# Two loop levels of a transformer-block kernel written out as a straight program on one Trainium2 core

## What was changed

`windows` becomes one Python loop over windows 1 to 31 and `periods` one over the 8 batches, with constant arguments everywhere. Three conditions that told "the last pair" by `i` being a constant now compare `i` with its last value. The order of the instructions on each engine is as before; the register arithmetic, the branches and the register copies go, and each engine's program grows by the copies of the loop bodies.

```diff
--- before.py
+++ after.py
@@ -272,15 +272,8 @@
         def windows(eng, step):
 
 
-            def pair(i, more):
-                with eng.Fori(1, NT - 1) as t:
-                    step(i, t, i * NT + t)
-                step(i, NT - 1, i * NT + (NT - 1))
-                if more:
-                    step(i + 1, 0, i * NT + NT)
-            with eng.Fori(0, PAIRS - 1) as i:
-                pair(i, True)
-            pair(PAIRS - 1, False)
+            for it in range(1, PAIRS * NT):
+                step(it // NT, it % NT, it)
 
         def is_window(t, n):
             return isinstance(t, int) and t == n
@@ -314,10 +307,8 @@
 
         def periods(eng, batch):
 
-            batch(0, True, False)
-            with eng.Fori(1, B - 1) as b:
-                batch(b, False, False)
-            batch(B - 1, False, True)
+            for b in range(B):
+                batch(b, b == 0, b == B - 1)
 
         block = ctx.enter_context(nc.Block())
 
@@ -544,7 +535,7 @@
                     if prev:
                         store(w, s, *before, it - 1)
 
-                if is_window(t, NT - 1) and not isinstance(i, int):
+                if is_window(t, NT - 1) and i < PAIRS - 1:
                     for w in S:
                         sp.wait_ge(w["s_ln0"], it * 3 + 3)
                         sp.nop(nofuse=True)
@@ -1469,7 +1460,7 @@
             dve.wait_ge(s_xs_in, 64)
 
             def window(i, t, it):
-                ahead = not (is_window(t, NT - 1) and isinstance(i, int))
+                ahead = not (is_window(t, NT - 1) and i == PAIRS - 1)
                 turn(0, t, it)
                 if is_window(t, NT - 1) and ahead:
                     dve.wait_ge(s_xs0_in, i * 64 + 128)
@@ -1670,7 +1661,7 @@
 
             def window(i, t, it):
                 turn(0, t, it)
-                turn(1, t, it, ahead=not (is_window(t, NT - 1) and isinstance(i, int)))
+                turn(1, t, it, ahead=not (is_window(t, NT - 1) and i == PAIRS - 1))
             windows(gp, window)
             for name in "DC":
                 blk(name, Y, 1, NT - 1, PAIRS * NT - 1)
```

## The program it belongs to

```python
# attention block, 16 heads of 16, for each of 8 batches
alignment = einsum('bhqd,bhkd->bhqk', inner, outer) / scale
attn = softmax(alignment) * aperture * expression
attn = attn / (attn.sum(-1) + 1e-8)
converged = einsum('bhqk,bhkd->bhqd', attn, v)        # rotated, then @ Wout
# second block, 2 layers, windows of 128 positions
q, k, v = split(shift_token(x) @ wqkv); q, k = rotary(l2norm(q)), rotary(l2norm(k))
x = x + local_attention(q, k, v) @ wo                # a window sees itself and the one before
a, g = split(layernorm(shift_token(x)) @ w1 + b1)
x = x + (a * gelu(g)) @ w2 + b2
```

## Baseline

| | us |
|---|---|
| runs | 5584.57, 5596.64, 5597.72 |
| median of the runs | 5596.64 |
| the profiled execution | 5589.1 |
| its span, first to last instruction | 5587.3 |
| PE busy | 5159.0 (92%) |
| DVE busy | 4149.6 (74%) |
| ACT busy | 2768.1 (50%) |
| POOL busy | 1136.2 (20%) |

### Its profile

The page is one execution under the profiler, slowest core; times in us unless marked ns, Lnnn a source line. Parts: engine busy times, 40 slices in busy tenths (PEclk is TensorE's granted clock), DMA queues, the critical chain, the costliest instruction groups (busy, mean ns, idle before and its releaser), DMA issues.

```text
span 5587.3 us, 93191 instructions
## 1 busy us (share of the span) xinstructions
PE 5159.0 (92%) x29772; PEld 3087.8 (55%) x29772; DVE 4149.6 (74%) x10975; ACT 2768.1 (50%) x5457; POOL 1136.2 (20%) x1469
## 2 busy tenths in 40 slices
PE   4899898999989997999999999999999999999998
PEld 1233333333333334777776777777767777777776
DVE  4787777787777784777777777776777777777776
ACT  0555555555555564444444444444444544445444
POOL 2202021111112001222222222222222222222221
PEclk7999999999999999999999999999999999999999
DMA  4422233322233221000000000000000000000000
GB/s 108 105 48 56 40 62 45 63 50 46 51 54 61 39 39 33 11 7 7 9 8 28 7 11 7 6 11 28 7 11 6 7 9 26 11 9 8 7 8 6
DMA packets 165077, 160.91 MB, mean 29 GB/s; under 512 B 26228, under 2 KB 157128, under 8 KB 164560
## 3 DMA queue, kind: packets, MB, share of 16 engines
q1 hardware_dynamic: 164688, 156.42, 13.2%
HBM read 111.48 MB, written 44.09 MB: 28 GB/s over the span
## 4 chain that ended last, share of the span: by engine, by line
PE 73%; DVE 16%; issue 6%; SPq 1%; POOL 1%; DMA 1%; ACT 0%; DVEq 0%; POOLq 0%; ACTq 0%
PE psum L875 13%; PE psum L807 9%; PE psum L637 8%; PE psum L667 7%; PE psum L655 6%; PE psum L782 6%; DVE mx L1153 5%; PE psum L846 4%; PE psum L855 4%; PE psum L838 4%; PE psum L830 3%; PE psum L819 2%; DVE big_s L1349 2%; DVE big_s L1364 1%; PE psum L627 1%
## 5 line engine op out<-in xcount | busy, mean ns | idle before, releaser
L1153 DVE TENSOR_REDUCE mx<-psum 128x1 f32<-128x512 f32 x2048 | 1322.6, 687 | 405.8 <-PE psum L637 395.6
L938 ACT ACTIVATE pr<-psum 128x1024 f32<-128x1024 f32 x1024 | 1021.2, 1023 | 868.4 <-PE psum L655 860.4
L637 PE MATMUL psum<-stack 96*128 96x512 bf16 x2048 | 748.7, 396 | 170.2 <-DVE mx L1153 101.9
L995 ACT ACTIVATE big_s<-big_s,mxl_s 128x256 f32<-128x256 f32 x1024 | 507.5, 496 | 654.3 <-DVE mxl_s L1357 654.3
L875 PE MATMUL psum<-hlT_s,w_sb 128*128 128x128 f32 (+1 forms) x6144 | 786.5, 281 | 24.3 <-DVE hlT_s L1394 22.0
L875 PEld LDWEIGHTS psum<-hlT_s,w_sb 128*128 128x128 f32 (+1 forms) x6144 | 692.5, 179 | 158.0 <-ACT hlT_s L1010 55.3
L807 PE MATMUL psum<-wqkv_sb,uT_s 128*128 128x512 f32 x1536 | 747.8, 610 | 1.0 <-DVE uT_s L1310 1.0
L637 PEld LDWEIGHTS psum<-stack 96*128 96x128 bf16 x2048 | 199.4, 97 | 886.3 <-DVE mx L1153 381.7
L655 PE MATMUL psum<-stack 99*128 99x512 bf16 x2048 | 627.9, 389 | 31.4 <-issue 25.7
L667 PE MATMUL psum<-pr,vg 128*32 128x512 f32 x4096 | 564.6, 624 | 0.4 <-ACT pr L938 0.4
L830 PE MATMUL psum<-kT_s,qz_s 128*128 128x256 f32 x2048 | 516.8, 391 | 0.0
(11 more groups left out here) (165 smaller groups left out, 6565.1 us busy)
## 6 DMA issues: line engine op xcount, KB each, us to landing
stack<-parts_d SPq DMA_DIRECT2D x384, 128.0 KB, 5.8
parts_d<-parts SPq DMA_DIRECT2D x64, 384.0 KB, 2.6
hn<-in_x SPq DMA_DIRECT2D x8, 1024.0 KB, 8.1
xr<-in_x SPq DMA_DIRECT2D x8, 1024.0 KB, 5.5
x_d<-xr SPq DMA_DIRECT2D x8, 1024.0 KB, 8.7
tab<-tab_d SPq DMA_DIRECT2D x32, 256.0 KB, 2.6
mask_s<-in_mask SPq DMA_DIRECT2D x64, 128.0 KB, 2.2
out_x<-o_s SPq DMA_DIRECT2D x64, 128.0 KB, 1.7
```

Source lines behind the costliest of these rows:

```text
L637: pe.matmul(psum[:, to, :], stack[0:KS, g % 2, 0, u % 2, h, a * P:(a + 1) * P], stack[0:KS, g % 2, 1, kh, h, :], start=True, stop=True).th ...
L938: act.activation(pr[:, e % 2, 2 * pair:2 * pair + 2, :], psum[:, 2 * pair:2 * pair + 2, :], ACT.Exp, scale=DH ** -0.5).then_inc(s_exp, 1)
L995: ins = act.activation(w["big"][:, h, :], w["big"][:, h, :], ACT.Exp, bias=w["mx"][:, h:h + 1], accum_out=w["z"][:, h:h + 1])
L1153: dve.tensor_reduce(mx[:, u % 2, m, kh:kh + 1], psum[:, src, :], AX.X, ALU.max).then_inc(s_max, 1)
```

## Forecast, written ahead of the run

PE, busy 92% of the span, bounds the kernel; gains come from its stops and slow stretches. Terms 53.3 + 23.2 + 10.1 + 8.2 + 2.2 = 97.0 us off 5589.1 give 5492; forecast 5495 us, range 5470 to 5518.

## Timing with the edit

Run time went down by 1.7%.

The straight program takes 5496.09 us (median of four runs, 5492.18 to 5497.84), the kernel before on the same chip 5590.60 us: a ratio of 0.983, 95% interval 0.9813 to 0.9847, so 94.5 us less. The forecast was 5495 us. The profiled executions differ by 5587.3 - 5490.1 = 97.2 us of span; the sum of the prediction was 97.0.

A forecast was written before the change was run, and what follows sets the result against it.

The forecast's parts named there:

- Batch edges: First units of batches 2 to 6, entered by a branch back, become straight: 53.3 us gained, PE's slow clock included.
- Inner and outer tile edges: Tiles 1 to 5 of pairs 0 to 2 gain 23.2 us; tile 0 of pairs 1 and 2 gains 10.1 us.
- Registers, tile part: DVE's address and wait arithmetic in a tile's first quarter: 0.34 us in each of 24 looped tiles, 8.2 us gained.
- the other quarters I set at nothing: Register arithmetic in a tile's remaining quarters: no gain, since PE's queue covers them.
- Registers, attention part, and the clock: Seventh unit gains 0.37 us in six looped batches, 2.2 us; PE's slow stretches only spread the forecast, 5471 to 5510 us.
- The input at tile 7: DVE's 5.7 us wait for the next pair's input DMA stays in three pairs; no gain taken.
- The straight program waits for its own code: Rival, whole program: 235 instruction packets, 76 extra, each stopping PE 4.79 us; 364 us added, about 5860 us; chance 2%.
- Something else is awaited at the batch edges: Rival: input or operand transfers surface at batch edges, so only the tile part gains; about 5548 us; chance 5%.
- The stops were hidden anyway: Rival, all edges: only branches go and the idle time was already covered; no change, about 5592 us; chance 3%.

The follow-up runs named there:

- Run 3: Changed kernel with batches 1 to 5 and the looped tiles each in a one-trip loop, keeping registers but no branch back: 5502.40 us, ratio 0.9847.
- Run 7: Changed kernel with SP issuing the next pair's input (tiles 0 to 5) at the start of tile 7, ahead of the stores: 5476.12 us, ratio 0.9802.
- run 1: Kernel before with only the batch loop written out, both tile loops kept: 5585.86 us, ratio 1.0002.
- run 4: Kernel before with its inner tile loops and batch loop kept but their branch targets announced (hint_back_edge): 5541.69 us, ratio 0.9913.
- run 6: Kernel before with the first instruction of DVE's inner tile loops put at the start of a 256-instruction block: 5564.52 us, ratio 0.9965.
- run 5: Kernel before with two tiles in each inner loop body, so two branches back in a pair instead of five: 5584.39 us, ratio 0.9995.
- run 8: Kernel before with batches written out, tiles looped, and DVE's inner tile loops starting at a 256-instruction block: 5512.43 us, ratio 0.9855.

## Looking back

### Why the prediction was right

**Batch edges.** Forecast 53.3 us; measured 186.4 - 5 x 26.52 = 53.8 us. Taking the price from a copy of the same code that was reached without a branch got PE's stop, its slow clock and the waits behind them in one number; the five stops alone are 25.7 us of the chain.

**Inner and outer tile edges.** Forecast 23.2 and 10.1 us. Run 3 puts the twenty inner edges at 21.9 us, and tile 0 of pairs 1 and 2 went from 108.57 and 109.85 to 104.16 us each, 10.1 us.

**Registers, tile part: mis-sized.** The term "0.34 us ... for the 24 looped tiles: 8.2 us" measured 0.22 us a tile, some 5 us. The first quarter did lose its 0.34 us (33.08 to 32.74 us, as in the earlier trace rows). The step that failed is "the other quarters I set at nothing": the last one grew from 19.61 us in a looped tile before, which stands here, to 19.68 us:

```profile
5224.47:5244.08 19.61, 19.57 (x103) 13.66 (x102) 16.18 (x48) 10.79 (x30) 5.14 (x6) 1.00 0.06 20
```

The second grew by as much. Part of what one quarter gives is taken up by its neighbours.

**Registers, attention part, and the clock.** The batch part ended 60.2 us earlier (2168.1 to 2107.9 us to the first tile), 6.4 us more than the edges, where 2.2 were forecast. The seventh unit gave its 0.37 us in four of the six batches and about 2 us in two, where a slow stretch went with it; the rest comes from fewer slow stretches of PE elsewhere and from an earlier start of 1.1 us by the end of batch 0. The two errors of about 4 us cancel, which is why the sum came out at 97.0 for 97.2; within each part the working is good to some 4 us, not to 0.2. That 5495 us came within 1.1 us of the median is partly luck as well: by the medians the change is worth 94.5 us, and four runs of the kernel before lie 14.4 us apart.

**The input at tile 7.** Taken as unchanged: three waits of 17.4 us before, 18.5 us after. Run 7 shows that it was elapsed time, with PE's slow clock behind it: 18.0 us.

**The rivals.** *The straight program waits for its own code:* the packet count was as worked out, 235, and pair 3, which used to read nothing in its looped tiles, reads now and is still 1.0 us faster over five tiles. No read of code that comes next in order stopped an engine visibly: the longest stop with nothing to wait for in the changed kernel's chain is 0.90 us. The Trainium skill, page "Runtime: NRT & Kernel Launch", section "Instruction fetch mechanics", has it that code is read ahead in order, at a cost mostly hidden; the trace agrees. *Something else is awaited at the batch edges:* out, by run 1's batch part. *The stops were hidden anyway:* out, by runs 3, 4 and 6. What no rival held is run 1: that half of the change, done alone, would have been worth nothing.

### What to carry to other kernels

Price a loop's branch by a copy of its body that is reached by falling through: the first trip, the last, a peeled one. The branch costs little; what costs is a target that has to be read again, and that depends on the body's length (PE in run 5) and on where the code happens to lie (DVE in runs 1, 6 and 8). So an edit far ahead of a loop can move its price by tens of us: after any change look for idle time with nothing to wait for at every edge, and for instruction packets in the loop's tiles. If a loop has to stay, give it a place before taking its time for the loop's own; announcing its target helped here too, by what means is open.

### What was not expected

The same two loops, untouched, cost 1.55 us and nothing an edge at one place, 4.8 and 1.7 us at another: 530 and 522.8 us for five tiles became 547 and 531 us (run 1). The scale of this, larger than the whole tile part's gain, was in no term of the prediction.

With the edges gone, the batches became copies of each other. In the profiled execution of the changed kernel the sixth unit takes 38.66 to 38.82 us in all six of batches 1 to 6, PE's clock at 0.91 each time, where batch 5 had it at 1.00 before:

```profile
545.49:584.31 38.82, 34.29 (x157) 12.81 (x157) 26.74 (x51) 18.41 (x22) 5.30 (x6) 0.91 0.20 47
...
1528.85:1567.51 38.66, 34.14 (x157) 12.78 (x157) 26.74 (x51) 18.41 (x21) 5.30 (x6) 0.91 0.20 47
```

The forecast had spread this over 39 us of range; instead the slow stretches came back at the same places in every batch, and the runs lie closer together (5.7 us from lowest to highest in four, 14.4 us in the four of before). Run 7, with the same batch code, is less regular: its sixth unit takes 37.3 us in batches 1 and 2. Why they fall into step was not tried.
